# Sharing the weighing of the exponentials between VectorE and GpSimd

**Trace summary.** How to read it: one execution, slowest core, us unless ns; L and a number is a source line. 1 busy time by engine, 2 the same in 40 slices (tenths; PEclk the granted TensorE clock), 3 DMA queues, 4 the chain that set the end, 5 groups by cost and what they waited for, 6 DMA issues and landing times.

```text
span 1464.6 us, 22901 instructions; the slowest of 8 cores (1454.5 to 1464.6 us)
## 1 busy us (share of the span) xinstructions
PE 1331.8 (91%) x8556; PEld 733.6 (50%) x8556; DVE 1237.9 (85%) x1242; ACT 1040.2 (71%) x1684; POOL 543.0 (37%) x486
## 2 busy tenths in 40 slices
PE   7979989999999999999989977999879888689997
PEld 3424434444343444444333335676566665567875
DVE  5587979999989999998997879998889888686754
ACT  3566857968778688787786858889888797771221
POOL 3230211202202122021120258787799888670000
PEclk9969989999999999999999988999989999899999
DMA  5211201111112010110100016333245564110101
GB/s 136 77 61 30 73 9 65 44 48 55 37 30 73 22 59 16 59 51 15 30 1 30 1 46 185 94 118 105 74 137 152 152 200 144 58 44 0 58 15 44
DMA packets 53934, 97.00 MB, mean 66 GB/s; under 512 B 6368, under 2 KB 10592, under 8 KB 53824
## 3 DMA queue, kind: packets, MB, share of 16 engines
q1 hardware_dynamic: 53824, 95.54, 21.3%
HBM read 91.26 MB, written 4.26 MB: 65 GB/s over the span
## 4 chain that ended last, share of the span: by engine, by line
PE 47%; DVE 25%; ACT 9%; issue 9%; POOL 8%; DMA 2%; SPq 0%; DVEq 0%; POOLq 0%; ACTq 0%
DVE pre_p L1641 9%; PE psum L2104 8%; PE psum L2118 8%; PE psum L2036 7%; DVE h L1491 5%; POOL dbu L1039 5%; PE psum L2241 4%; PE psum L2267 4%; PE psum L1970 3%; PE psum L2061 3%; PE psum L1976 2%; PE psum L1860 2%; DVE pre_x L1602 2%; ACT pre_p L1267 2%; ACT ch L1103 2%
## 5 line engine op out<-in xcount | busy, mean ns | idle before, releaser
L1641 DVE TENSOR_TENSOR pre_p<-pre_p,psum 128x2048 f32<-128x2048 f32 x192 | 437.2, 2278 | 65.7 <-ACT pre_p L1267 62.6
L1267 ACT ACTIVATE pre_p<-psum 128x1024 f32<-128x1024 f32 x384 | 372.3, 1024 | 109.2 <-PE psum L2104 107.7
L1491 DVE TENSOR_TENSOR_SCAN h<-psum,carry,dbu 128x512 f32<-128x512 f32 x256 | 316.8, 1271 | 47.5 <-ACT psum L1090 30.6
L1039 POOL TENSOR_TENSOR dbu<-dtx,bb 128x1024 f32<-128x1024 f32 x128 | 303.9, 2374 | 1.6 <-DMA bb<-b_rows 1.3
L2104 PE MATMUL psum<-diag_a,pre_r 32*128 32x512 f32 x1536 | 257.4, 661 | 11.6 <-ACT pre_p L1267 7.7
L1970 PE MATMUL psum<-ident,h 128*128 128x128 f32 x1024 | 164.1, 291 | 55.6 <-ACT ch L1103 30.7
L1090 ACT ACTIVATE psum<-dt,aneg 128x512 f32<-128x512 f32 x256 | 179.8, 704 | 43.8 <-DVE h L1491 41.3
L1103 ACT ACTIVATE ch<-psum,ct 128x256 f32<-128x256 f32 x436 | 183.8, 481 | 36.6 <-PE psum L1970 36.3
L2118 PE MATMUL psum<-pre_p,pre_z 128*32 128x256 f32 x3072 | 193.8, 394 | 15.7 <-DVE pre_p L1641 15.7
L2036 PE MATMUL psum<-pre_xt,win 128*128 128x387 f32 x512 | 191.0, 518 | 14.9 <-DMA win<-w_in 5.3
L962 POOL TENSOR_TENSOR pre_e<-pre_e,pre_rounded 128x384 f32<-128x384 f32 x64 | 69.3, 1083 | 352.1 <-ACT pre_e L1259 352.1
(11 more groups left out here) (140 smaller groups left out, 1591.7 us busy)
## 6 DMA issues: line engine op xcount, KB each, us to landing
bb<-b_rows SPq DMA_DIRECT2D x128, 256.0 KB, 3.7
win<-w_in SPq DMA_DIRECT2D x96, 256.0 KB, 2.7
piece<-w SPq DMA_DIRECT2D x8, 1024.0 KB, 5.7
raw<-w SPq DMA_DIRECT2D x8, 1024.0 KB, 7.3
pre_xt<-x_pre SPq DMA_DIRECT2D x7, 774.0 KB, 6.1
wout<-w_out SPq DMA_DIRECT2D x8, 256.0 KB, 4.9
xres<-x_tm SPq DMA_DIRECT2D x2, 1024.0 KB, 6.9
x<-xres SPq DMA_DIRECT2D x2, 1024.0 KB, 6.6
```

The costliest lines, as they stand in the source:

```text
L1039: nc.gpsimd.tensor_tensor(dbu[:, u % 2, :, :], dtx[:, pair(q), :], bb[:, u % BB_RING:u % BB_RING + 1, :].to_broadcast([P, 2, TC]), ALU.mul ...
L1267: nc.scalar.activation(to, ARG_HALF[half], ACT.Exp).then_inc(exp_done, 1)
L1491: nc.vector.tensor_tensor_scan(h[:, H_SLOT[u], j, :], DA[j][:, :], dbu[:, u % 2, j, :], carry[:, c.par, n, i:i + 1], ALU.mult, ALU.add).th ...
L1641: nc.vector.tensor_tensor(weights, weights, dtx_t.unsqueeze(2).broadcast_to([P, 4, NS, ROWS]), ALU.mult)\
```

**Old kernel.**

- time, median of 2 runs: 1463.06 us (1462.93 to 1463.19)
- the profiled execution: 1466.4 us
- its span on the slowest core: 1464.6 us
- spans of the eight cores: 1454.5 to 1464.6 us
- mean granted TensorE clock of the slowest core: 0.956
- busy over the span: TensorE, VectorE, ScalarE, GpSimd: 91%, 85%, 71%, 37%
- the same from 400 to 500 us (initial state): 97%, 93%, 77%, 17%

**Task.**

```python
dt = softplus(einsum('blr,dr->bld', dt, dt_proj_w) + dt_proj_b)
A = -exp(A_log)
deltaA = exp(einsum('bld,dn->bldn', dt, A))
deltaB_u = einsum('bld,bln,bld->bldn', dt, Bm, x)
def step(h, inp):
    dA_t, dBu_t, c_t = inp
    h = dA_t * h + dBu_t
    return h, einsum('bdn,bn->bd', h, c_t)
```

**Modification.** Of the 24 steps of a chunk, the odd ones from 9 to 23 are shared. In them VectorE multiplies the first half of the exponentials (64 of the 128 channels, 1024 of 2048 elements per partition) and now waits for the first exponential only. GpSimd multiplies the second half, in place, in float32 as before. It takes dt*x from SBUF: ScalarE copies the part needed for two steps (128 x 128 elements) there, once for every four steps in which there are shared ones, four times a chunk. Whoever waited for the weighing (TensorE before it sums over t or writes dt*x again, ScalarE at the end of the stage) also waits for GpSimd's halves.

```diff
+SHARED = tuple(s for s in range(GROUPS) if s % SLOTS_PER in (9, 11, 13, 15, 17, 19, 21, 23))
+COPIED = sorted({g // 4 for g in SHARED})
...
+def shared_below(count):
+
+    return sum(s < count for s in SHARED)
...
+        dtxt_sb = over("dtxt_sb", [P, 2, 2, 2 * ROWS], "xlo_rest", 2048)
...
+        def wait_weighed(eng, count):
+
+            eng.wait_ge(weighed, count)
+            if shared_below(count):
+                eng.wait_ge(half_weighed, shared_below(count))
...
+            def pre_weigh_half(g):
+
+                pool.wait_ge(dtxt_copied, COPIED.index(g // 4) + 1)
+                pool.wait_ge(exp_done, 2 * g + 2)
+                weights = pre_p[:, g % P_RING, 2:4, :, :]
+                dtx_t = dtxt_sb[:, g // 4 % 2, g % 4 // 2, :].rearrange("p (a c) -> p a c", c=ROWS)
+                nc.gpsimd.tensor_tensor(weights, weights, dtx_t.unsqueeze(2).broadcast_to([P, 2, NS, ROWS]), ALU.mult)\
+                    .then_inc(half_weighed, 1)
...
                 if s in START_STEP:
                     pre_start(START_STEP[s])
+                if s in SHARED:
+                    pre_weigh_half(s)
                 if s in EXCESS_STEP:
                     pre_excess(*EXCESS_STEP[s])
...
+            def pre_copy_dtxt(hb):
+
+                act.wait_ge(dtxt_full, hb + 1)
+                if shared_below(4 * (hb - 1)):
+                    act.wait_ge(half_weighed, shared_below(4 * (hb - 1)))
+                rows = DTXT[hb % 2].rearrange("p (a e c) -> p a e c", e=2, c=P)[:, :, 1, 2 * ROWS:]
+                nc.scalar.activation(dtxt_sb[:, hb % 2, :, :], rows, ACT.Copy).then_inc(dtxt_copied, 1)
...
                 for half in range(2):
                     pre_exp(s, half)
+                if DTXT_STEP.get(s) in COPIED:
+                    pre_copy_dtxt(DTXT_STEP[s])
...
-                act.wait_ge(weighed, GROUPS - 4 + 4 * j)
+                wait_weighed(act, GROUPS - 4 + 4 * j)
...
-                dve.wait_ge(exp_done, 2 * g + 2)
-                weights = pre_p[:, g % P_RING, :, :, :]
+                parts = 2 if g in SHARED else 4
+                dve.wait_ge(exp_done, 2 * g + parts // 2)
+                weights = pre_p[:, g % P_RING, 0:parts, :, :]
                 column = g % 4 * P
-                dtx_t = DTXT[g // 4 % 2][:, column:column + P].rearrange("p (a c) -> p a c", c=ROWS)
-                nc.vector.tensor_tensor(weights, weights, dtx_t.unsqueeze(2).broadcast_to([P, 4, NS, ROWS]), ALU.mult)\
+                dtx_t = DTXT[g // 4 % 2][:, column:column + parts * ROWS].rearrange("p (a c) -> p a c", c=ROWS)
+                nc.vector.tensor_tensor(weights, weights, dtx_t.unsqueeze(2).broadcast_to([P, parts, NS, ROWS]), ALU.mult)\
                     .then_inc(weighed, 1)
...
-                    pe.wait_ge(weighed, 4 * (hb - 1))
+                    wait_weighed(pe, 4 * (hb - 1))
...
-                pe.wait_ge(weighed, 2 * j + 2)
+                wait_weighed(pe, 2 * j + 2)
```

More of the change, by code:

```diff
@@ L521, in layer @@
         weighed = sem("weighed")
+        half_weighed = sem("half_weighed")
+        dtxt_copied = sem("dtxt_copied")
         summed = sem("summed")
```

**Estimate beforehand.** VectorE was taken to bound each chunk from step 10, costing some 7 us; relieved, TensorE binds and meets the silu (3 to 4 us), leaving 3 to 4 us over eight chunks, about 28 us: 1436 us, range 1422 to 1453.

**Effect.** The kernel now needs 2.4% more time.

The changed kernel takes 1500.43 us (median of 11 executions, 1490.95 to 1616.90) against 1462.95 us before; the ratio is 1.0245, 95% interval 1.0215 to 1.0275. It is slower, where a gain of 27 us was forecast. In the two profiled executions the span grew by 25.5 us, from 1464.6 to 1490.1 us.

The account below looks back on a forecast made before the run.

Parts of the forecast that it names:

- a gain of 27 us: Whole kernel: predicted 1436 us, range 1422 to 1453, against 1462.95 before; chance 0.42 of faster by over 2%.
- VectorE holds the end from step 10 of a chunk on: Initial-state stage: the chain of waits runs through TensorE for ten steps, then along VectorE from step 10.
- giving half a weighing to GpSimd: Shared steps of a chunk: one weighing takes 2276 ns, so half saves VectorE about 1.1 us, eight times.
- 9 us of a chunk: Initial-state stage: eight halved weighings save this much, more than the 7 us to be had; TensorE then binds.
- GpSimd's half: Shared steps: about 2.4 us, like its same-size product in the second stage; GpSimd mostly idle, sum needed two steps later.
- the strongest way to the other side: Slow GpSimd halves or delayed dt*x and sums cost TensorE 3 us a shared step; near 1495 us; slower: chance 0.04.
- ScalarE's copies of dt*x: Initial-state stage: some 0.25 us each, fitting where ScalarE waits for the projection.
- 7 us of a chunk are lost to VectorE: Initial-state stage: of a 94.8 us chunk TensorE's work is about 87; some 7 us go to waiting for VectorE.
- the 87 that the prediction added up: TensorE's work per chunk: 70.6 us of arguments, sums and projections, plus some 17 of dt and x projections and transposes.
- The price of ScalarE's silu: Step 21: two silu with table loads, about 5.5 us, hidden before; TensorE then meets them at 3 to 4 us.
- the forecast of 28 us: Initial-state stage: 3 to 4 us gained a chunk after the silu, over eight chunks.
- GpSimd's speed from the second stage: Its half in the initial-state stage should take about 2.4 us, as its product of the same size does there.

**Why the prediction was wrong.**

The main cause of the slowdown: while GpSimd multiplies its half in SBUF, VectorE's instructions that take both inputs from SBUF, and its roundings, stand still. In the changed kernel this cost VectorE 85.7 us on core 4, counted over the median of the same instructions with nothing of GpSimd beside them. VectorE shed 68.9 us of weighing (437.2 to 368.3 us), and its other instructions, unchanged in number and size, took 94.7 us more. With all of the change left in, but GpSimd's product cut to a sixteenth, the kernel took 1465.92 us instead of 1500.43, the mean convolution tap fell from 935 to 683 ns, and VectorE was busy 75 us less. A product of the same size added to the old kernel, which nobody reads, made its span 51 us longer and a chunk (384 tokens, 24 steps) 7.0 us; zeros that GpSimd wrote in its place, for a longer time, made a chunk only 1.7 us longer.

Point by point:

- That VectorE holds the end from step 10 of a chunk on was right. With GpSimd's product cut to a sixteenth, so that VectorE is relieved and not disturbed, the way from the projection at step 10 to the arguments of step 22 took 43.1 us, against 47.1 before.
- That giving half a weighing to GpSimd saves about 1.1 us of VectorE was right for the weighing itself (2.28 to 1.21 us), and wrong as "9 us of a chunk" for VectorE. This is the step that failed: the sum counted what leaves VectorE and nothing for what GpSimd's new work does to the rest of VectorE's list. A full weighing, with one input in PSUM, runs beside GpSimd undisturbed (at most 2290 ns before and after), and the taps, scans, sums and roundings that follow do not: they took 94.7 us more. The change shortened the one kind of work that was safe and laid GpSimd's product beside the kind that is not.
- GpSimd's half was predicted at about 2.4 us and took 2.47 on average. TensorE waited 2.8 us in all for the halves. So the strongest way to the other side, in which TensorE waits for slow halves and the time ends near 1495 us, came near the measured 1500.43 us by luck: in fact it was VectorE that was held up.
- ScalarE's copies of dt*x were priced at 0.25 us, measured at 297 ns, and did no harm: they are all in the run of 1465.92 us.
- "7 us of a chunk are lost to VectorE" was too much. With the product cut and the silu taken out, a chunk fell from 94.67 to 90.91 us, 3.8 us. There TensorE was busy 270.1 us of three chunks of 272.7, so its own work, waits inside its products included, is nearer 90 us a chunk than the 87 that the prediction added up, and the rest of the difference isn't VectorE's. The kernel before had it in its trace: on core 4 TensorE's idle time before the sums over t, for VectorE, is 7.5 us in the same three chunks, 2.5 us each, and the page has 15.7 us in the whole run:

```profile
L2118 PE MATMUL psum<-pre_p,pre_z 128*32 128x256 f32 x3072 | 193.8, 394 | 15.7 <-DVE pre_p L1641 15.7
```

- The price of ScalarE's silu, which TensorE meets once VectorE is relieved, 3 to 4 us a chunk, was right: 3.5 us. But 3.8 less 3.5 leaves 0.3 us a chunk, not 3 to 4. So even without the stopping by the halves the forecast of 28 us was far too high: with the product cut to a sixteenth the span fell by 9.6 us (1464.6 to 1455.0), most of it outside the middle chunks.

The trace before the change had shown the mechanism: on core 4, VectorE's instructions beside GpSimd's small products of 384 elements took 27.4 us more than at the median of the same instructions with nothing beside them. In its timeline:

```profile
425.07 1.22 POOL L962 TENSOR_TENSOR pre_e<-pre_e,pre_rounded 128x384 f32<-128x384 f32 x1 [18.72 <-ACT pre_e L1259]
...
425.34 1.37 DVE L1615 SCALAR_TENSOR_TENSOR pre_r<-pre_r,pre_e 128x384 f32<-128x384 f32 x1
```

An instruction with a median of 553 ns takes 1.37 us there and ends after the product. The prediction took GpSimd's speed from the second stage, and that stage could not show it: VectorE's scans there have an operand in PSUM, and take 1271 ns on average before and after. The Trainium skill, "SBUF — State Buffer", section "Who interferes with whom", says that a VectorE instruction with two SBUF inputs contends with a GpSimd instruction that reads SBUF, and one with at most one SBUF input, outside the modes that use both ports, does not. The trace agrees: up to 2754 ns for a tap of 619, at most 2290 for a weighing of 2280.

What stays open: holding the product back until VectorE has ended its scan or convolution spared the taps (665 ns), but VectorE was busy only 22 us less than before the change, since GpSimd's small products then met it, and the kernel took 1503.08 us, with TensorE waiting 34.2 us for the halves. Whether a place exists where the product neither stops VectorE nor comes late is not shown. How much of the whole loss comes from GpSimd's small products starting later was not shown by a run of its own; on core 4 the excess beside them alone grew from 27.4 to 37.7 us.

**What to carry to other kernels.**

Before work goes from VectorE to GpSimd, list what VectorE will run beside it: here, instructions with an input in PSUM were safe, those with two inputs in SBUF, and roundings, stopped until GpSimd was done. Look for the longest, not the mean, time of a VectorE line beside GpSimd's work; in the kernel before, a few instructions at two to two and a half times the median told it (taps of 619 ns up to 1328, roundings of 354 up to 907). And when a wait is taken away, price what it was hiding by a run without it: here the silu ate 3.5 of the 3.8 us a chunk that the relief could give.

**What the runs showed of the hardware that was not expected.**

- A rounding of 0.35 us beside a product of GpSimd took 2.39 us, to the product's end: the stop is whole, not a share.
- It depends on what GpSimd does: fills of 128x1024 (0.96 us each) left taps at 621 ns at most but stretched a rounding to 1.07 us; products held both.
- A reduction of 2048 elements, with one input in SBUF, took 2273 to 2280 ns after the change and 2273 to 2283 before, also where a small product of GpSimd ran beside it (at 437 us).
